# Modes pass scales one part further ahead, first modes loaded as whole rows, weights loaded by SyncE

## The diff under test

Five edits. VectorE scales three parts ahead instead of two in the modes pass. The first turn's modes are loaded by four transfers (one for each half of the partitions and each of the high and low parts) as whole rows into `first_raw`, which lies in the half of `g_t` that is not yet used, and VectorE casts and doubles them channel by channel into `first_modes`; before, eight transfers wrote `first_modes` directly, each value twice. GpSimd casts and fetches the first two channels of the next turn before it stores the strips of this one. The weights are issued by SyncE, four transfers behind the chunks of each image, where GpSimd issued four for every eight chunks done in the first half of the pass. The counts of the semaphores follow.

```diff
@@ forward_pass, block.sync, in image(b) @@
+                    for r in range(4):
+                        sp.dma_start(wt[r * C:(r + 1) * C, b], w_v[r, :, b]).then_inc(weights_in, 16)
@@ forward_pass, block.gpsimd @@
-                for s in range(MODES // 4):
-                    pool.wait_ge(z_done, (s + 1) * CHUNKS)
-                    for r in range(4):
-                        pool.dma_start(wt[r * C:(r + 1) * C, s], w_v[r, :, s]).then_inc(weights_in, 16)
                 pool.wait_ge(weights_in, 16 * MODES)
@@ modes_pass, block.vector @@
-                scaled(0)
-                scaled(1)
+                for s in range(3):
+                    scaled(s)
...
                 for s in range(PARTS):
-                    if s + 2 < PARTS:
-                        scaled(s + 2)
+                    if s + 3 < PARTS:
+                        scaled(s + 3)
@@ gradient_pass @@
+        first_raw = g_t[:, 1].rearrange("p g h v c -> p (g h v c)")[:, 0:2 * CH * 2 * MODES].rearrange("p (t w) -> p t w", t=2)
@@ gradient_pass, block.sync @@
                 for half in range(2):
                     for part in range(2):
-                        for twice in range(2):
-                            sp.dma_start(first_modes[half * SIDE:(half + 1) * SIDE, :, part, twice].bitcast(F32),
-                                         od[0].rearrange("(t r) (c v) -> t r c v", t=2, c=C)[part, :, 0:CH]
-                                         ).then_inc(first_staged, 16)
+                        sp.dma_start(first_raw[half * SIDE:(half + 1) * SIDE, part],
+                                     od[0, part * RI:(part + 1) * RI, 0:CH * 2 * MODES]).then_inc(first_staged, 16)
@@ gradient_pass, block.gpsimd @@
+                def ready(n, c):
+
+                    twice(n, c)
+                    fetch(n + 1 + (c + STAGES) // CH, (c + STAGES) % CH)
+
                 for c in range(STAGES):
                     fetch(1, c)
+                for c in range(STAGES):
+                    ready(0, c)
...
-                    for c in range(CH):
-                        following = c + STAGES
-                        if isinstance(n, int) and n + 1 >= TURNS:
-                            continue
-                        twice(n, c)
-                        fetch(n + 1 + following // CH, following % CH)
+                    last = isinstance(n, int) and n + 1 == TURNS
+                    for c in range(STAGES, CH):
+                        if not last:
+                            ready(n, c)
+
+                    if not last:
+                        for c in range(STAGES):
+                            ready(n + 1, c)
                     for pair in range(HG // 2):
                         put_aside(n, pair)
@@ gradient_pass, block.tensor @@
-                pe.wait_ge(first_staged, 8 * 16)
                 for c in range(CH):
+                    pe.wait_ge(first_doubled, c + 1)
@@ gradient_pass, block.vector, ahead of the turns @@
+                dve.wait_ge(first_staged, 4 * 16)
+                for c in range(CH):
+                    V.tensor_copy(first_modes[:, c], first_raw[:, :, None, c * 2 * MODES:(c + 1) * 2 * MODES]
+                                  .to_broadcast([P, 2, 2, 2 * MODES])).then_inc(first_doubled, 1)
```

More of the change, by code:

```diff
@@ L723, in gradient_pass @@
         staged = [sem(f"staged{i}") for i in range(STAGES)]
-        first_staged, doubled = sem("first_staged"), sem("doubled")
+        first_staged, first_doubled, doubled = sem("first_staged"), sem("first_doubled"), sem("doubled")
         g_ps, g_done = sem("g_ps"), sem("g_done")
@@ L943, in _ @@
                 for slot in range(STAGES):
-                    pool.wait_ge(staged[slot], 2 * 16 * ((TURNS - 1) * (CH // STAGES) + 1))
+                    pool.wait_ge(staged[slot], 2 * 16 * ((TURNS - 1) * (CH // STAGES) + 2))
             @block.tensor
```

## The program it belongs to

```python
def _L0_conv_ref(x, W):                      # W: (32, 32, 32, 32)
    xf = jnp.fft.rfft2(x, axes=(1, 2))
    low = xf[:, :32, :32, :]
    out_low = jnp.einsum('bxyc,xycd->bxyd', low, W.astype(xf.dtype))
    # zero-padded back to the full spectrum
    return jnp.fft.irfft2(out_f, s=(h, w), axes=(1, 2))

def _L1_conv_ref(x):
    pooled = _avg_pool3_same(x)
    grad_x = _depthwise3(pooled, kx)         # Sobel kernels / 4
    grad_y = _depthwise3(pooled, ky)
    return jnp.sqrt(grad_x * grad_x + grad_y * grad_y + 1e-06)

def _gn(v, G=16, eps=1e-5): ...              # group norm, 16 groups of 2 channels

x = x + _L0_conv_ref(_gn(x), L0_conv_W)
x = x + _L1_conv_ref(_gn(x))
```

## Baseline

| | |
|---|---|
| time, median of 3 runs | 4473.16 us (4451.13 to 4474.09) |
| profiled execution | 4461.58 us, span 4459.7 us |
| PE busy | 4079.7 us (91%) |
| DVE busy | 3789.8 us (85%) |
| ACT busy | 3136.6 us (70%) |
| POOL busy | 553.9 us (12%) |
| DMA | 893.33 MB, mean 200 GB/s |
| chain that ended last | PE 74%, issue 4%, DMA 1% |

### One profiled run, no edit

One profiled execution on the slowest core, in us unless ns is written; L12 is line 12 of the kernel. 1 busy time (PEld: TensorE's weight loads), 2 busy tenths in 40 slices (PEclk: granted clock), 3 DMA queues, 4 the chain that ended last, 5 costly groups with the idle time before them and its releaser, 6 DMA issues.

```text
span 4459.7 us, 137239 instructions
## 1 busy us (share of the span) xinstructions
PE 4079.7 (91%) x48474; PEld 2540.0 (57%) x48474; DVE 3789.8 (85%) x5963; ACT 3136.6 (70%) x4490; POOL 553.9 (12%) x1031
## 2 busy tenths in 40 slices
PE   7899996389999999999999999999999999999984
PEld 2333443256666566666666666666666666666653
DVE  8889995568898888989887989898979897989884
ACT  1222224468888788878887888788878887888774
POOL 0000000011211111111111111111111112111000
PEclk9999997589999999999999999999999999999997
DMA  9999993276666666766666666666656666666663
GB/s 372 383 382 384 410 410 125 81 151 183 173 179 175 180 160 176 184 157 180 179 171 166 181 164 184 167 179 171 184 154 181 179 179 164 179 173 177 189 147 98
DMA packets 202701, 893.33 MB, mean 200 GB/s; under 512 B 53329, under 2 KB 53473, under 8 KB 130321
## 3 DMA queue, kind: packets, MB, share of 16 engines
q1 hardware_dynamic: 176544, 859.45, 65.5%
q0 software_dynamic: 25456, 24.84, 2.9%
HBM read 603.03 MB, written 281.09 MB: 198 GB/s over the span
## 4 chain that ended last, share of the span: by engine, by line
PE 74%; issue 4%; DMA 1%; ACT 0%; SPq 0%; POOL 0%; DVE 0%; ACTq 0%; POOLq 0%; DVEq 0%
PE gps L1036 54%; PE yps L977 16%; PE mps L955 3%; PE mps L977 1%; DMA out_dram<-xb 0%; PE mps L1010 0%; SPq L875 0%; DMA first_modes<-mixed_modes 0%; ACT mag L1147 0%; DMA g_t<-strip_y 0%; ACT aside L1104 0%; POOL stage L915 0%; ACT phi L1122 0%; PE gps L955 0%; POOL strip_y L927 0%
## 5 line engine op out<-in xcount | busy, mean ns | idle before, releaser
L1036 PE MATMUL gps<-phi,hmat 64*128 64x512 f32 (+1 forms) x10368 | 1630.0, 397 | 44.7 <-issue 35.0
L1130 ACT ACTIVATE sq<-gps 128x1024 f32<-128x1024 f32 x1168 | 1199.8, 1027 | 452.6 <-PE gps L1036 452.3
L1036 PE MATMUL gps<-plo,hmat 64*128 64x512 f32 (+1 forms) x10368 | 1506.9, 372 | 7.4 <-issue 7.2
L1036 PEld LDWEIGHTS gps<-phi,hmat 64*128 64x128 f32 x10368 | 865.0, 187 | 569.8 <-issue 477.5
L1036 PEld LDWEIGHTS gps<-plo,hmat 64*128 64x128 f32 x10368 | 958.8, 187 | 194.7 <-issue 23.0
L1208 DVE TENSOR_TENSOR ssum<-sq 128x512 f32<-128x512 f32 x1168 | 807.5, 691 | 229.6 <-ACT sq L1130 152.3
L1191 DVE TENSOR_TENSOR xb<-xb,yps 128x520 f32<-128x520 f32 x1152 | 797.0, 692 | 226.8 <-PE yps L977 226.7
L1140 ACT ACTIVATE mag<-ssum,eps_t,gscale 128x512 f32<-128x512 f32 x1152 | 941.7, 817 | 0.0
L1218 DVE SCALAR_TENSOR_TENSOR xb<-xb,mean,mag 128x516 f32<-128x516 f32 x1152 | 864.9, 751 | 5.0 <-issue 4.5
L977 PE MATMUL yps<-g_t,eh_t 64*32 64x260 f32 x18432 | 799.8, 395 | 60.9 <-issue 59.6
L1199 DVE TENSOR_TENSOR plo<-xb,phi 128x520 fp32r<-128x520 f32 x1168 | 810.8, 694 | 30.1 <-PE gps L1036 5.4
(11 more groups left out here) (112 smaller groups left out, 1372.0 us busy)
## 6 DMA issues: line engine op xcount, KB each, us to landing
xb<-x_dram SPq DMA_DIRECT2D x1152, 256.0 KB, 4.7
xa<-x_dram SPq DMA_DIRECT2D x128, 2048.0 KB, 14.7
out_dram<-xb SPq DMA_DIRECT2D x576, 448.0 KB
raw<-mixed_modes POOLq DMA_DIRECT2D x484, 32.0 KB, 4.3
mixed_modes<-split SPq DMA_DIRECT2D x8, 1024.0 KB
strip_y<-aside POOLq DMA_DIRECT2D x256, 16.2 KB, 3.6
g_t<-strip_y SPq DMA_DIRECT2D x4, 1040.0 KB, 7.0
wt<-w_dram POOLq DMA_DIRECT2D x32, 128.0 KB, 8.0
```

Source lines behind the costliest of these rows:

```text
L1036: last = T.matmul(gps[s.two][:, d].rearrange("p (r v) -> p r v", r=RB)[:, blocks], hmat[rows, v, d, near], part[rows, s.three, blocks, u * ...
L1130: A.activation(sq[:, s.two], gps[s.two][:], ACT.Square).then_inc(sq_done, 1)
```

## On the chip

New time over old: 0.9858, so faster.

| | before | changed |
|---|---|---|
| time, median | 4462.99 us (4451.13 to 4474.09, 4 runs) | 4398.20 us (4395.02 to 4406.05, 4 runs) |
| profiled execution, span | 4459.7 us | 4399.0 us |
| PE busy | 4079.7 us | 4056.8 us |
| DVE busy | 3789.8 us | 3795.4 us |
| mean granted clock | 0.958 | 0.964 |

The ratio is 0.9858, with a 95% interval of 0.9821 to 0.9895: 63 us off 4463.

A forecast was written before the change was run, and what follows sets the result against it. Bounds: the x stream in the forward pass, a closed loop over the engines in the modes pass, TensorE in the gradient pass. Terms 29 + 10 + 8 = 47 us (weights 0) off 4473 gave 4426 us, range 4400 to 4455.

The forecast's parts named there:

- The modes pass was forecast at 29 us: Modes pass: scaling one part earlier opens the loop through VectorE; 30 us off, less 1.2 for the cast moved forward.
- the new loop: Modes pass: what remains is os, transposes back, mix, os; about 12.2 us a part with xt.
- the tail's 10.24 us: End of the modes pass, parts without sx and xt, 847.76 to 858.00; taken as the form of the remaining loop.
- The 1.2 us charged for the scaling moved to the front: Modes pass: cost of the cast sx moved to the front, taken off the 30 us gain.
- five at 6 less 1.2: Modes pass: five parts change, each by 6 us, 30 us off, less 1.2 for the cast moved forward.
- The weights were put at 0: Forward pass: some 15 us lost while weights came, at 373 GB/s against 402 later; expected spread, not removed.
- The feared opposite: Forward pass: weights in SyncE's queue hold up x chunks, 8 us in each of eight images; near 4490 us; slower 0.04.
- The start of the gradient pass was forecast at 10 us: Gradient pass start: four whole-row loads issued in 3 us, landing near 894 instead of 905.02; x loads move forward; 10 us.
- The turns were forecast at 8 us: Heads of turns: TensorE waits 10.0 us for GpSimd's stage cast behind strip stores; 8 us off.
- the starting point: Time of the kernel before, taken as 4473 us, from which the forecast 47 us were subtracted.

## Afterwards

### Why the time came out below the range

**The main cause** of the gain is the closed loop of the modes pass. Before, each part's scaling on VectorE stood behind the previous part's products, and TensorE, ScalarE and VectorE went through one chain, 18.3 us to a part. With the scaling a part earlier five parts came at 10.9 us each on the mean, and the pass fell from 145.8 to 109.9 us, 35.9 of the 60.7 us by which the two spans differ. With this edit undone the pass took 147.2 us, and with this edit alone 110.8 us.

**The modes pass was forecast at 29 us: right mechanism, size too small.** The failing step was the length of a part in the new loop, put at 12.2 us: the tail's 10.24 us plus the 1.99 us of ScalarE's copies xt. The xt copies do not lengthen the loop by their own time. They run from 774.72 to 776.79 us while TensorE starts the transposes back at 774.97, and the first copy to mx, which follows them on ScalarE, needs those transposes anyway:

```profile
772.99 1.93 ACT L589 ACTIVATE os<-ops 128x1024 f32<-128x1024 f32 x1 [0.19 <-PE ops L643]
774.72 2.07 ACT L582 ACTIVATE xt<-small 128x256 f32<-128x256 f32 x4
...
774.97 1.92 PE L656 MATMUL ops_t<-ident_t,os 128*64 128x128 f32 x8 [1.45 <-ACT os L589]
...
776.58 1.12 ACT L599 ACTIVATE mx<-ops_t 64x512 f32<-64x512 f32 x2
...
784.10 1.93 ACT L589 ACTIVATE os<-ops 128x1024 f32<-128x1024 f32 x1 [0.39 <-PE ops L643]
```

From os to os is 11.1 us. From the end of os to the first copy to mx is 1.66 us here, and 1.23 in the tail, which has no xt (797.01 to 798.24): 0.4 us is all that xt costs. The 1.2 us charged for the scaling moved to the front cost nothing either: VectorE waits there for split, and the first split came 18.7 us after the first scaling, 18.6 before. Five parts at 7.2 us are 36, where five at 6 less 1.2 made 29.

**The weights were put at 0 and brought about 8 us.** The failing step was that the loss they cause in the forward pass would be spread over it and none of it removed. With the weights on SyncE the forward pass ended at 718.0 to 720.0 us in four kernels, with GpSimd's early weights at 726.4 to 728.2 in three, and with GpSimd's weights spread over the pass at 724.8 in one. The loss is one of place: the landings of the x chunks show what each group of four weight loads costs. In the second half of the pass sixteen chunks took 81.9 us without weights and 85.4 to 86.2 us with one group among them, which makes 3.9 us to a group through SyncE and 4.1 through GpSimd. Through GpSimd all eight groups lay among the chunks. Through SyncE the last lay behind them, and the first behind the sixteenth chunk, which landed at 90.0 to 90.4 us instead of 93.9 in the spread kernel. These 3.5 us are the group that no chunk waits for, and part of the 6.1 us between the spread kernel and those on SyncE. Early groups cost more (two of them made sixteen chunks last 90.4 to 91.9 us), which goes with the 2.5 us between the early and the spread kernels. Some 2.5 us are left that a queue could account for; the four kernels on SyncE differ by 2.0 us among themselves, so this isn't shown.

The Trainium skill, in "DMA: Bandwidth & Descriptors", section "Issuing engine by pattern", says that the hardware path, from SyncE, "is generally faster"; what a group cost the x stream doesn't show it here, and a load took 10.7 us to land from SyncE and 8.0 us from GpSimd. Its section "Specifications" asks for pieces of at least 512 B for the full rate; this case agrees for SyncE, whose 32 loads show as 32768 packets of under 512 B (77905 in the changed kernel, 45137 with the weights back on GpSimd): a group of 0.52 MB cost 3.9 us, where the stream's 410 GB/s would make it 1.3. The feared opposite, that weights in SyncE's queue would hold up the x chunks by 8 us in each image, 64 in all, didn't come at that size: it was 3.9 us to a group, no more than through GpSimd, and 57 chunks of x were issued in the first 300 us, 54 before.

**The start of the gradient pass was forecast at 10 us and gave 7.6.** The forecast had the four loads of whole rows issued in 3 us and landed some 6 us after the first issue. They were issued in 2.48 us, but landed 8.20 us after the first issue (844.12 to 852.32): the failing step was the time from the last issue to the landing, which stayed at 5.7 us (5.9 before) and was put at about half. With the first cast, TensorE had the modes 8.2 us sooner than before (22.8 us after the last correction of dc instead of 31.0). The other 0.6 us went behind that, where TensorE's last wait was now one of 1.70 us for x, whose 24 loads take 11.7 us to issue. The stage took 43.0 to 43.2 us in the three kernels that load the modes directly and 35.0 to 38.8 in the five that load rows.

**The turns were forecast at 8 us and came out 9.2 us shorter, which isn't evidence for the forecast.** TensorE's wait of 10.0 us for GpSimd's cast did go, and came back as 10.5 us with the strip stores first. But TensorE's idle time in the turns is 150.3 us before and 158.3 after (length less busy time), so it did not fall; its busy time fell, from 3315.5 to 3298.4 us with the same number of matmuls. The windows from the first addition of y to the last ghost columns, of the kernel before and of the changed one (the second column is the length, the third TensorE's busy time):

```profile
917.22:4383.10 3465.88, 3315.53 (x43056) 2185.43 (x43056) 3015.56 (x4628) 2856.74 (x4061) 520.48 (x973) 0.98 0.66 173
```

```profile
865.42:4322.10 3456.68, 3298.35 (x43056) 2182.04 (x43054) 3016.63 (x4628) 2856.08 (x4061) 523.03 (x978) 0.98 0.66 173
```

Eight kernels with the same work in the turns took 3451.1 to 3483.9 us, and the two orders overlap in this (3452.3 to 3473.0 old, 3451.1 to 3483.9 new). What of the 9.2 us is the order's stays open. TensorE's idle time, though, divides the eight without overlap by another edit: in the three kernels that load the first modes directly it was 145 to 151 us of the turns, and in the five with row loads and casts 158 to 171 us (the lengths, 3451.1 to 3465.9 and 3456.7 to 3483.9 us, do overlap). With nothing but the direct loads put back, the turns were 5.6 us shorter than in the changed kernel, and its median time, 4397.11 us, isn't above the changed kernel's. So the 7.6 us won at the start may be paid back in the turns; by what, no run shows.

The sum, then: 35.9 + 8.2 + 7.6 + 9.2 - 0.3 = 60.6 us in the profiled pair (60.7 before rounding); 29 + 0 + 10 + 8 = 47 were forecast. The median of the kernel before was also taken at 4473 us and settled at 4463 with one more run, which took 10 us off the starting point; the measured gain of 65 us off 4473 would have ended at 4408, within the range. The direction was right, and the mechanism in the modes pass and at the start; that of the weights was wrong, and that of the turns isn't shown. The time fell 1.8 us below the range, because two terms were too small by 15 us together and the starting point was 10 us too high.

### What to carry to other kernels

When one engine's small operation for the next part stands in program order behind its long work for this part, look for a loop that closes through it, and make it one part earlier: the gain is the old period less the period of the next loop. To size the next loop, lay the operations of the remaining chain side by side in time, and don't add an operation that runs beside another engine's. A stage of a few tens of microseconds is judged by landmarks in several traces; the total of two single executions varies by as much. Small loads beside a stream that fills the DMA engines held it up wherever they stood among its chunks here (some 4 us for each four); look whether the last of them can go behind its last chunk, where nothing waits for them.

### What the runs showed of the hardware

TensorE pauses at heads of turns where its loop over the turns goes round, with no wait that the trace shows. In the five kernels with the casts of the first modes it is one pause of 6.8 to 9.8 us at each of six heads; in the three with direct loads it comes in pieces, none over 4.6 us. Why the code ahead of the loop should matter, no run shows. In the changed kernel, one such place and the windows around it:

```profile
1508.16 1.12 PE L984 MATMUL yps<-g_t,eh_t 64*32 64x260 f32 x16 [8.25 <-issue]
```

```profile
1490.00:1500.00 10.00, 9.68 (x124) 5.52 (x120) 7.73 (x12) 8.11 (x14) 2.02 (x4) 1.00 0.79 204
1500.00:1508.00 8.00, 0.00 (x0) 0.00 (x0) 0.69 (x1) 1.95 (x4) 2.00 (x4) 0.82 0.86 243
1508.00:1513.00 5.00, 4.84 (x43) 3.25 (x43) 2.56 (x4) 1.02 (x1) 0.00 (x0) 0.60 0.13 41
1513.00:1518.00 5.00, 5.00 (x72) 3.35 (x72) 4.13 (x8) 4.63 (x7) 1.62 (x3) 1.00 0.05 13
```

The granted clock was 1.00 (2.4 GHz) before the pause and 0.60 on the mean of the 5 us behind it, part of them at 1.2 GHz: the sixteen y matmuls took 1.12 us instead of 0.67. The Trainium skill, in "TensorE: Matmul & The Clock Gate", section "HAM oscillation — how this bites in real kernels", describes waits of TensorE with a slow restart behind each; this trace agrees, by 1.12 against 0.67 us. The modes pass shows it in the large: TensorE was idle for 78.6 of its 145.8 us before, at a granted clock of 0.58, and for 46.6 of 109.9 us after, at 0.64.
